# Building the first tile's repeated rows by TensorE with 0/1 matrices in place of 18 transfers, in a DLRM kernel on 8 cores

## The chip, the cores and the metric

The kernel runs on the 8 cores of one Trainium2 chip, each with 256 of the 2048 batch rows and no exchange between them. The metric is the device time of one launch in microseconds, which is that of the slowest core. Times inside an execution are counted from the start of a core's span.

## The reference

```python
x = stack(tbl_i[ids[:, i]] for i in range(39))       # (B, 39, 16), float32
h = x
for i in range(3):                                    # W_i: (39 * Fk, 128), Fk = 39, 64, 64
    out = relu(einsum('bfd,bgd,fgs->bsd', x, h, W_i.reshape(39, Fk, 128)) + b_i)
    if i != 2: h, direct = out[:, :64], out[:, 64:]
    else:      direct = out
    outs.append(direct)
z = sum(concat(outs, axis=1), axis=-1)                # (B, 256)
y = relu(relu(concat(z, dense_ctx) @ W_top1 + b_top1) @ W_top2 + b_top2) @ W_top3
```

Each of the three interaction layers multiplies every field by every row of h, element by element, and contracts the products with a weight matrix.

## The kernel before

**Tiles.** A core's 256 rows are cut into 9 tiles: tile 0 and the last of 16 rows, the others of 32. A tile has COLS = 16 times its rows as columns, 256 or 512, and the fields as partitions. Tile 0 is short so that its layers start early.

**How x gets into place.** GpSimd gathers table rows (L399), several fields at a time (5 gathers for tile 0, 10 for a full tile). Stores (L391) write them field by field into x_rows in device memory. There every field is a row of COLS words, and 20 fields are repeated behind the 39 (the wrap, L437, a copy within device memory; for tile 0 ScalarE stores these rows itself from the gathered ones). From x_rows SyncE loads three forms:

- x_base (L446): the 39 fields three times, 117 partitions. One buffer, used for one tile after the other. ScalarE copies it into a PSUM bank (copy_x, L746), which is the second factor of layer 0.
- x_pairs (L452): 7 chunks of 117 partitions, the fields shifted by 0 to 20 places, the first factor of layer 0. The first chunks and the rest have a semaphore each.
- x_wide (L458): 10 slots of 128 partitions, each of four fields 32 times, the first factor of layers 1 and 2. A ring of two, tile 1 in the second buffer. In that buffer W1 and W2 also stand raw at the start, until their high and low parts are made.

**A layer.** VectorE makes the products of a unit of 1 to 4 chunks (L570). A "full" unit goes to TensorE in float32 (L656). For "pool" and "own" units ScalarE rounds the products (z_hi, L755), and GpSimd or VectorE subtracts for the low part (z_lo, L367). TensorE contracts both (L645, L633). EARLY_LO is the number of the first pool units whose low part VectorE makes; GpSimd waits for them before it goes on to its own. ScalarE evicts h of the next layer to PSUM, 32 partitions at a time (finish, L776).

**The order.** VectorE goes through layer 1 of tile j, layer 0 of tile j + 1, layer 2 of tile j, and so on. Layer 0 of tile 0 stands ahead of all and has units of its own (the last entry of PLAN), which are all full. In ScalarE's list copy_x(j + 1) stands ahead of the seventh round of layer 1 of tile j:

```python
                for i, u in enumerate(split_units(1)):
                    if i == COPY_X_AT and j < LAST:      # COPY_X_AT = 6
                        copy_x(j + 1)
                    ...
                    round_z(j, 1, u)
```

TensorE does the same list of layers. Ahead of layer 0 of tile 0 it has WARM_UP = 5 matmuls of 256 columns (L710).

**SyncE's list** is one queue of transfers in a fixed order. At the start it is: ids, store tile 0, base, pairs and wide rows of tile 0 (the wide rows in three parts of four transfers), store and wrap of tile 1, store of tile 2, base and pairs of tile 1, wide rows of tile 1 once the weights are made, wrap of tile 2, the weights of the top layers (load_top, L469 to L473). load_base(1) waits until the products of tile 0's layer 0 are made.

Of the kernel before, what the change touches and what calls it, by code (L numbers as in the profile page):

```python
# [24 lines left out]
F32 = mybir.dt.float32  # L25
# [51 lines left out]
    ((2, "full"), (3, "full"), (2, "full")),  # L77
# [7 lines left out]
EARLY_LO = 2  # L85
# [69 lines left out]
FIRST_ENDS = sorted({min(c1 for _, _, c1 in units(1) if 3 * c1 >= i * X_SLOTS) for i in range(1, 4)})  # L155
FIRST_WIDE = list(zip([0] + FIRST_ENDS[:-1], FIRST_ENDS))

# [53 lines left out]
def wrap_parts(j):  # L211

    n = GATHER_FIELDS[j]
    parts = [(FIELDS, 0, WRAP // n, n), (FIELDS + WRAP // n * n, WRAP // n, 1, WRAP % n)]
    return [part for part in parts if part[3]]

# [6 lines left out]
STORES = [len(store_parts(j)) + (0 if j else len(wrap_parts(j))) for j in range(TILES)]  # L224

def build(nc, t):
    with ExitStack() as ctx:
        def sb(name, shape, dt=F32):
            return ctx.enter_context(nc.sbuf_tensor(name, shape, dt))  # L230
# [26 lines left out]
        tower = sb("tower", [P, 2, ROWS])  # L257

# [4 lines left out]
        stage = x_wide[:, 1, :]  # L263
# [21 lines left out]
        spare, late = h_bank[h_place(LAST, X_AGAIN)], h_bank[h_place(LAST, H2_A)]  # L285
        top1_bank = (acc0[:, 0:ROWS], acc0[:, ROWS:2 * ROWS], spare[:, 0:ROWS], spare[:, ROWS:2 * ROWS])
# [18 lines left out]
        base_loaded = sem("x_base_loaded")  # L305
        first_pairs_loaded = sem("first_pairs_loaded")
        pairs_loaded = sem("x_pairs_loaded")
        first_wide_loaded = [sem(f"first_wide_loaded{i}") for i in range(len(FIRST_WIDE))]
# [24 lines left out]
        def wide_of(j, t0, t1):  # L333

            return chunks_of(x_wide[:, j % WIDE_RING, :], j, t0, t1)

# [57 lines left out]
        def _(pool):  # L394
# [9 lines left out]

            pool.wait_ge(ids_loaded, 16)
# [19 lines left out]
        def _(sp):  # L425
# [29 lines left out]
            def load_wide(j, t0, t1, done):  # L455

                for q in range(QUARTERS):
                    sp.dma_start(wide_of(j, t0, t1)[q * QUARTER:(q + 1) * QUARTER],  # L458
                                 window(j, q * X_SLOTS, [[0, QUARTER]], t0, t1)).then_inc(done, 16)
# [26 lines left out]
            for j in range(LAST):  # L486
                if j == 0:
                    store_fields(2)
# [4 lines left out]
                if j == 0:  # L493
                    wait_weights(sp, (1, 2))
                else:
                    wait_z_made(sp, j - 1, 2)
                load_wide(j + 1, 0, X_SLOTS, wide_loaded[(j + 1) % WIDE_RING])
                if j + 2 < TILES:
                    if j:
                        store_fields(j + 2)  # L500
                    wait_stored(j + 2)
                    wrap_rows(j + 2)
                if j == 0:
                    load_top()
# [5 lines left out]
        def _(dve):  # L510
# [21 lines left out]

            weights_lo(0)
            weights_lo(1)
            weights_lo(2, end=len(W2_FIRST_UNITS))

            def products(j, layer, owed=None):
# [3 lines left out]
                for u, c0, c1 in units(p):  # L541
                    if layer == 0 and c0 == first_pairs(j):
                        dve.wait_ge(pairs_loaded, 16 * PAIR_GROUPS * (j + 1))
                    for part, (first_slot, end) in enumerate(FIRST_WIDE):
                        if j == 0 and layer == 1 and c0 == first_slot:
                            dve.wait_ge(first_wide_loaded[part], 16 * QUARTERS)
# [28 lines left out]

            def sum_tile(source, k, j):
# [14 lines left out]
            dve.wait_ge(x_again_made, 1)  # L591
            dve.wait_ge(first_pairs_loaded, 16 * PAIR_GROUPS)
            products(0, 0)

            for j in range(TILES):
# [5 lines left out]
                if j < LAST:  # L601
                    dve.wait_ge(first_pairs_loaded, 16 * PAIR_GROUPS * (j + 2))
                    dve.wait_ge(x_again_made, j + 2)
                    owed = products(j + 1, 0, owed)
# [11 lines left out]
        def _(pe):  # L616
            def contract(j, layer, acc, between=None):
# [31 lines left out]
                def whole(u, c0, c1, final):  # L649
# [3 lines left out]
                    for c in range(c0, c1):  # L653
                        r, w = operands(c)
                        w_of = w_full[layer][r, w, :] if p != FIRST else w_raw[0][r, c, :]
# [7 lines left out]
                for i, (part, u) in enumerate(order):  # L663
                    if between and i == len(order) * 3 // 4:
                        between()
                    steps[part](*units(p)[u], final=((part, u) == order[-1]))

# [39 lines left out]

            pe.wait_ge(x_stored[0], 16 * STORES[0])
# [3 lines left out]
            contract(0, 0, acc0)  # L712
# [27 lines left out]
        def _(act):  # L740
# [91 lines left out]
            copy_x(0)  # L832
# [89 lines left out]
```

## Time and profile before

| | |
|---|---|
| time, median of 3 runs | 394.64 us (394.31 to 395.92) |
| the profiled execution: its own time | 394.96 us |
| its span (core 1, the slowest) | 393.3 us |
| medians of the spans of cores 0 to 3 and 4 to 7 | 391.7 and 383.2 us |
| busy: TensorE, VectorE, ScalarE, GpSimd | 327.5, 281.2, 244.7, 258.8 us |
| DMA traffic | 42.89 MB, mean 109 GB/s |

The page of the profile is of the slowest core. A busy share is an average over the whole span. In the first 20 us no layer is computed, from there to about 70 us tile 0 goes through its three layers, and behind that a full tile takes about 39 us.

### The profile page before, as it was taken

What the parts mean: (1) busy time and instruction counts of PE and PEld (TensorE: products, weight loads), DVE (VectorE), ACT (ScalarE), POOL (GpSimd) and SP (SyncE); (2) the same over time, 40 slices, a digit from 0 to 9 for tenths busy, and PEclk for the clock granted to TensorE, in tenths of its full rate; (3) what the DMA queues carried; (4) which work ended last, traced back from release to release, by engine and by line L of the source; (5) the groups of instructions that cost most, each with busy time, mean ns of one, the idle gap of its engine ahead of it and who ended that gap; (6) DMA issues with size and microseconds to landing.
All of it is one profiled execution on the core that took longest, in us unless ns stands there. A gap on an engine that the chain in (4) does not pass through costs nothing.

```text
span 393.3 us, 4945 instructions; the slowest of 8 cores (381.9 to 393.3 us)
## 1 busy us (share of the span) xinstructions
PE 327.5 (83%) x1201; PEld 215.4 (55%) x1201; DVE 281.2 (72%) x299; ACT 244.7 (62%) x368; POOL 258.8 (66%) x181
## 2 busy tenths in 40 slices
PE   0054284979989999999999999999999999799997
PEld 0033272746645665566556555655565556468696
DVE  0321476579788978897889788979897988597420
ACT  0610734865787578657865886588658864875722
POOL 4774064778888888887898878765865476446320
PEclk9985596899999999999999999999999999899997
DMA  7754489999479562946293629371923050000000
GB/s 182 192 86 104 74 190 209 207 181 209 75 161 213 105 136 67 209 77 144 56 220 65 155 45 224 60 157 40 233 42 101 16 119 2 0 0 2 2 0 2
DMA packets 22945, 42.89 MB, mean 109 GB/s; under 512 B 15445, under 2 KB 17710, under 8 KB 20818
## 3 DMA queue, kind: packets, MB, share of 16 engines
q1 hardware_dynamic: 18934, 38.45, 45.4%
q0 software_dynamic: 2560, 0.66, 3.4%
q10 hardware_dynamic: 1423, 3.46, 3.0%
q8 instruction: 11, 0.18, 0.2%
q14 instruction: 17, 0.14, 0.1%
HBM read 41.89 MB, written 0.97 MB: 109 GB/s over the span
## 4 chain that ended last, share of the span: by engine, by line
PE 38%; ACT 25%; issue 15%; DVE 8%; DMA 7%; SPq 5%; ACTq 0%; POOL 0%; DVEq 0%; POOLq 0%
PE bank L656 16%; PE bank L645 13%; ACT bank L776 12%; ACT z_hi_pool L755 7%; PE bank L633 7%; DVE z_pool L570 6%; ACT z_hi_own L755 4%; DMA x_pairs<-x_rows 3%; DMA embedding_rows<-in_tables,table_row 2%; SPq L458 2%; SPq L452 2%; ACT direct L766 2%; PE bank L692 1%; DVE z_own L570 1%; DMA x_rows<-embedding_rows 1%
## 5 line engine op out<-in xcount | busy, mean ns | idle before, releaser
L367 POOL TENSOR_TENSOR z_lo_pool<-z_pool,z_hi_pool 128x1024 fp32r<-128x1024 f32 (+4 forms) x96 | 181.7, 1899 | 85.9 <-ACT z_hi_pool L755 77.5
L656 PE MATMUL bank<-z_full,w_full 128*128 128x512 f32 (+6 forms) x318 | 134.5, 559 | 0.0
L755 ACT ACTIVATE z_hi_pool<-z_pool 128x1024 fp32r<-128x1024 f32 (+4 forms) x98 | 83.5, 860 | 74.7 <-DVE z_pool L570 69.0
L776 ACT ACTIVATE bank<-bank,b 32x512 f32<-32x512 f32 (+1 forms) x144 | 86.1, 598 | 35.6 <-remote 17.9
L570 DVE TENSOR_TENSOR z_pool<-x_wide,bank 128x1024 f32<-128x1024 f32 (+2 forms) x90 | 84.2, 952 | 20.7 <-ACT bank L776 20.7
L399 POOL DMA_INDIRECT embedding_rows<-in_tables,table_row x80 | 76.6, 957 | 30.0 <-DVE z_lo_pool L367 14.4
L656 PEld LDWEIGHTS bank<-z_full,w_full 128*128 128x128 f32 (+3 forms) x318 | 61.0, 194 | 46.3 <-issue 41.4
L645 PE MATMUL bank<-z_hi_pool,w_hi 128*128 128x512 f32 (+5 forms) x169 | 72.5, 433 | 15.1 <-ACT z_hi_pool L755 14.2
L570 DVE TENSOR_TENSOR z_full<-x_wide,bank 128x1536 f32<-128x1536 f32 (+5 forms) x45 | 70.6, 1569 | 3.4 <-PE bank L656 3.4
L367 DVE TENSOR_TENSOR z_lo_own<-z_own,z_hi_own 128x1024 fp32r<-128x1024 f32 (+4 forms) x53 | 50.3, 949 | 31.3 <-ACT z_hi_own L755 31.2
L645 PE MATMUL bank<-z_hi_pool,w_lo 128*128 128x512 f32 (+5 forms) x169 | 62.7, 375 | 0.0
L633 PE MATMUL bank<-z_lo_pool,w_hi 128*128 128x512 f32 (+5 forms) x169 | 60.5, 426 | 0.3 <-POOL z_lo_pool L367 0.3
L645 PE MATMUL bank<-z_hi_own,w_hi 128*128 128x512 f32 (+3 forms) x88 | 35.1, 402 | 20.9 <-ACT z_hi_own L755 20.9
L645 PEld LDWEIGHTS bank<-z_hi_pool,w_hi 128*128 128x128 f32 (+2 forms) x169 | 32.5, 192 | 35.7 <-issue 31.6
L570 DVE TENSOR_TENSOR z_own<-x_wide,bank 128x1024 f32<-128x1024 f32 (+2 forms) x45 | 41.1, 914 | 9.3 <-ACT bank L776 9.3
L755 ACT ACTIVATE z_hi_own<-z_own 128x1024 fp32r<-128x1024 f32 (+4 forms) x53 | 42.5, 803 | 6.9 <-DVE z_own L570 5.3
L633 PEld LDWEIGHTS bank<-z_lo_pool,w_hi 128*128 128x128 f32 (+2 forms) x169 | 31.3, 189 | 15.0 <-issue 10.8
L645 PEld LDWEIGHTS bank<-z_hi_pool,w_lo 128*128 128x128 f32 (+2 forms) x169 | 32.8, 194 | 7.7 <-issue 3.6
L645 PEld LDWEIGHTS bank<-z_hi_own,w_hi 128*128 128x128 f32 (+1 forms) x88 | 17.1, 194 | 32.0 <-issue 29.9
L645 PE MATMUL bank<-z_hi_own,w_lo 128*128 128x512 f32 (+3 forms) x88 | 33.1, 379 | 0.0
L633 PE MATMUL bank<-z_lo_own,w_hi 128*128 128x512 f32 (+3 forms) x88 | 26.9, 370 | 0.0
L570 DVE TENSOR_TENSOR z_full<-x_pairs,bank 117x1536 f32<-117x1536 f32 (+2 forms) x11 | 15.5, 1408 | 10.7 <-issue 10.7
(38 smaller groups left out, 157.5 us busy)
## 6 DMA issues: line engine op xcount, KB each, us to landing
x_wide<-x_rows SPq DMA_DIRECT2D x28, 640.0 KB
x_pairs<-x_rows SPq DMA_DIRECT2D x21, 390.0 KB
x_pairs<-x_rows SPq DMA_DIRECT2D x21, 156.0 KB
x_wide<-in_W ACTq DMA_DIRECT2D x2, 1280.0 KB
x_base<-x_rows SPq DMA_DIRECT2D x21, 78.0 KB
embedding_rows<-in_tables,table_row POOLq DMA_INDIRECT x80
x_wide<-x_rows SPq DMA_DIRECT2D x4, 320.0 KB
x_pairs<-x_rows SPq DMA_DIRECT2D x6, 195.0 KB
```

Source lines behind the costliest of these rows:

```text
L367: eng.tensor_tensor(lo[r], z_of(kind, n)[r, m, cols], hi[r].bitcast(F32), ALU.subtract).then_inc(lo_made[kind], 1)
L399: pool.indirect_dma_start(out=rows[:, j % AHEAD, g * DIM:(g + 1) * DIM], out_offset=None, in_=t["tables"], in_offset=bass.IndirectOffsetOn ...
L452: sp.dma_start(chunks_of(x_pairs, j, c0, c1)[g * FIELDS:(g + 1) * FIELDS], window(j, shift(0, g), [[COLS[j], FIELDS]], c0, c1)).then_inc(d ...
L458: sp.dma_start(wide_of(j, t0, t1)[q * QUARTER:(q + 1) * QUARTER], window(j, q * X_SLOTS, [[0, QUARTER]], t0, t1)).then_inc(done, 16)
L570: nc.vector.tensor_tensor(out, fields, by, ALU.mult).then_inc(made[kind], 1)
L633: ins = nc.tensor.matmul(acc[:, cols], w_of[r, w, :], z[r, c - c0, :], start=False, stop=(final and c == c1 - 1))
L645: nc.tensor.matmul(acc[:, cols], part[layer][r, w, :], z_hi[kind][r, n % HI_RING[kind], c - c0, cols], start=(c == 0 and part is w_hi), st ...
L656: ins = nc.tensor.matmul(acc[:, cols], w_of, z_full[r, n % FULL_RING, c - c0, cols], start=(c == 0), stop=(final and c == c1 - 1))
L692: ins = nc.tensor.matmul(top2_bank[m][:, cols], wt2[:, k, m * P:(m + 1) * P], act1[:, k, cols], start=(k == 0), stop=(k == steps - 1))
L755: nc.scalar.activation(z_hi[kind][r, n % HI_RING[kind], m, 0:COLS[j]], z_of(kind, n)[r, m, 0:COLS[j]], ACT.Copy).then_inc(hi_made[kind], 1)
L766: nc.scalar.activation(direct01[half, j % 2, cols], acc[HALF:P, cols], ACT.Relu, bias=bias[HALF:P, :]).then_inc(done, 1)
L776: nc.scalar.activation(h[q * QUARTER:(q + 1) * QUARTER, cols], acc[src, cols], ACT.Relu, bias=bias[src, :]).then_inc(done, 1)
```

## The change

Tile 0's pairs and wide rows are no longer loaded. TensorE makes them from x_base: a matmul with a 0/1 matrix of 39 x 117 or 39 x 128 repeats each base row at the partitions that want it, into PSUM. The matrices come from an iota (GpSimd), a square and two comparisons (VectorE). VectorE multiplies the pairs out of PSUM by x_base. The wide rows are copied to x_wide, groups 0 and 1 of two slots by ScalarE, groups 2, 3 and 4 by VectorE. ScalarE's stores of tile 0's wrap and its copy_x(0) fall away. W1 and W2 stand raw in `top` in place of x_wide's second buffer, so wide rows of tile 1 can be loaded at once. SyncE's order is new: store, wrap, pairs and wide rows of tile 1 come first, then base rows of tile 1, store of tile 2, load_top, and the wrap of tile 2. Layer 0 of tile 0 has four units of 2, 2, 2 and 1 chunks, and EARLY_LO is 4 in place of 2.

```diff
-    ((2, "full"), (3, "full"), (2, "full")),
+    ((2, "full"), (2, "full"), (2, "full"), (1, "full")),
-EARLY_LO = 2
+EARLY_LO = 4
+SPREAD_SLOTS = 2
+SPREADS = X_SLOTS // SPREAD_SLOTS
+SPREAD_BY_ACT = 2
...
-        stage = x_wide[:, 1, :]
+        stage = top[:, :]
...
+        pairs_bank = (h_bank[0], h_bank[1], acc2, h_bank[2])
+        spread_bank = (z_own[:, 0, :], z_own[:, 1, :], acc1[:, :], h_bank[2][:, :], acc2[:, :])
...
# GpSimd, first of its list
+            nc.gpsimd.iota(distance[:, :], [[2, X_ROWS]], base=-FIELDS, channel_multiplier=-2,
+                           allow_small_or_imprecise_dtypes=True).then_inc(distance_made, 1)
# SyncE
             load_base(0)
-            load_pairs(0)
-            for part, (t0, t1) in enumerate(FIRST_WIDE):
-                load_wide(0, t0, t1, first_wide_loaded[part])
             store_fields(1)
             wait_stored(1)
             wrap_rows(1)
+            sp.wait_ge(x_wrapped, 16)
+            load_pairs(1)
+            load_wide(1)
+            wait_z_made(sp, 0, 0)
+            sp.wait_ge(wide_spread, SPREADS)
+            load_base(1)
+            store_fields(2)
+            wait_weights(sp, (1, 2))
+            load_top()
+            wait_stored(2)
+            wrap_rows(2)
# VectorE, behind the addition to W0
+            dve.wait_ge(distance_made, 1)
+            nc.vector.tensor_tensor(distance[:, :], distance[:, :], distance[:, :], ALU.mult
+                                    ).then_inc(distance_made, 1)
+            dve.wait_ge(distance_made, 2)
+            row = distance[:, :]
+            nc.vector.tensor_scalar(to_pairs[:, :, :, :], ..., float(FIELDS * FIELDS), None, ALU.is_equal)
+            nc.vector.tensor_scalar(to_wide[:, :, :, :], ..., float(FIELDS * FIELDS), None, ALU.is_equal)
# VectorE, layer 0 of tile 0
-            dve.wait_ge(x_again_made, 1)
-            dve.wait_ge(first_pairs_loaded, 16 * PAIR_GROUPS)
-            products(0, 0)
+            for u, c0, c1 in units(FIRST):
+                dve.wait_ge(pairs_spread, u + 1)
+                ...
+                nc.vector.tensor_tensor(z_full[...], fields, by, ALU.mult).then_inc(made["full"], 1)
+            copy_spread(SPREAD_BY_ACT)
# VectorE, in products(0, 1): the copies of groups 3 and 4 stand ahead of the units that use them
+                    if j == 0 and layer == 1 and c0 < X_SLOTS:
+                        groups = -(-c1 // SPREAD_SLOTS)
+                        dve.wait_ge(spread_copied["act"], min(groups, SPREAD_BY_ACT))
+                        while spreads_owed and spreads_owed[0] < groups:
+                            copy_spread(spreads_owed.pop(0))
+                        if groups > SPREAD_BY_ACT:
+                            dve.wait_ge(spread_copied["dve"], groups - SPREAD_BY_ACT)
# TensorE
+            pe.wait_ge(same_field_made, 2)
             pe.wait_ge(x_stored[0], 16 * STORES[0])
             (the five warm-up matmuls)
-            contract(0, 0, acc0)
+            pe.wait_ge(base_loaded, 16 * PAIR_GROUPS)
+            spread_pairs(0)
+            spread_pairs(1)
+            spread_wide(0)
+            spread_pairs(2)
+            contract_first(0)
+            spread_wide(1)
+            spread_pairs(3)
+            contract_first(1)
+            spread_wide(2)
+            contract_first(2)
+            contract_first(3)
+            spread_wide(3)
+            spread_wide(4)
# ScalarE
-            for part in wrap_parts(0):
-                wait_first_gathers(act, part)
-                store_part(act, 0, part).then_inc(x_stored[0], 16)
-            copy_x(0)
+            for i in range(SPREAD_BY_ACT):
+                act.wait_ge(wide_spread, i + 1)
+                nc.scalar.activation(spread_slots(i), spread_bank[i], ACT.Copy).then_inc(spread_copied["act"], 1)
```

spread_pairs(u) is one matmul of 256 columns a chunk with K = 39 rows, spread_wide(i) two of them (slots 2i and 2i + 1), contract_first(u) the contraction of unit u with the raw W0, one matmul a chunk. spread_wide(3) and (4) wait until all four products are made.

## Rows read from the trace of the kernel before

**Rows 1.** Spans and mean granted clock of the cores.

```profile
core 1: 393.3 us, clock 0.951
...
core 4: 383.5 us, clock 0.959
```

**Rows 2.** Timeline of core 1, head: start us, us, engine, line, operation, what, [idle before].

```profile
18.95 4.60 PE L710 MATMUL bank<-z_pool 117*128 117x256 f32 x10 [18.95 <-DMA x_rows<-embedding_rows]
19.42 2.94 SPq L446 DMA_DIRECT2D x_base<-x_rows  x3
...
22.37 0.94 POOL L399 DMA_INDIRECT embedding_rows<-in_tables,table_row  x1 [0.27 <-issue]
23.09 8.01 SPq L452 DMA_DIRECT2D x_pairs<-x_rows  x6
23.19 0.39 ACT L746 ACTIVATE bank<-x_base 117x256 f32<-117x256 f32 x1 [2.24 <-DMA x_base<-x_rows]
...
25.57 0.69 DVE L570 TENSOR_TENSOR z_full<-x_pairs,bank 117x512 f32<-117x512 f32 x1 [4.50 <-issue]
...
31.82 10.28 SPq L458 DMA_DIRECT2D x_wide<-x_rows  x12
...
32.89 4.60 PE L656 MATMUL bank<-z_full,z_pool 117*128 117x256 f32 x10 [5.18 <-issue]
...
41.50 3.63 ACT L776 ACTIVATE bank<-bank,b 32x256 f32<-32x256 f32 x8 [17.92 <-remote]
42.20 1.08 SPq L391 DMA_DIRECT2D x_rows<-embedding_rows  x2
...
45.18 0.57 SPq L437 DMA_DIRECT2D x_rows<-x_rows  x1
...
47.12 1.33 SPq L446 DMA_DIRECT2D x_base<-x_rows  x3
```

**Rows 3.** Timelines of core 1, copy_x(1), tile 1's pairs and the mark.

```profile
53.06 0.60 ACT L746 ACTIVATE bank<-x_base 117x512 f32<-117x512 f32 x1 [0.99 <-DMA x_base<-x_rows]
...
56.29 1.21 DVE L570 TENSOR_TENSOR z_pool<-x_pairs,bank 117x1024 f32<-117x1024 f32 x1
...
62.69 1.23 DVE L570 TENSOR_TENSOR z_own<-x_pairs,bank 117x1024 f32<-117x1024 f32 x1 [5.19 <-DMA x_pairs<-x_rows]
...
66.90 1.02 DVE L570 TENSOR_TENSOR z_pool<-x_wide,bank 128x256 f32<-128x256 f32 x2 [0.18 <-ACT bank L776]
...
94.60 1.21 DVE L570 TENSOR_TENSOR z_pool<-x_pairs,bank 117x1024 f32<-117x1024 f32 x1
```

**Rows 4.** Timelines of core 4, the same stretch.

```profile
25.75 1.10 PE L656 MATMUL bank<-z_full,z_pool 117*128 117x256 f32 x4 [1.60 <-DVE z_full L570]
...
29.01 1.02 SPq L391 DMA_DIRECT2D x_rows<-embedding_rows  x2
...
34.33 3.62 ACT L776 ACTIVATE bank<-bank,b 32x256 f32<-32x256 f32 x8 [10.40 <-PE bank L656]
35.21 0.57 SPq L437 DMA_DIRECT2D x_rows<-x_rows  x1
...
38.62 1.18 SPq L446 DMA_DIRECT2D x_base<-x_rows  x3
...
44.93 0.60 ACT L746 ACTIVATE bank<-x_base 117x512 f32<-117x512 f32 x1
...
48.69 1.21 DVE L570 TENSOR_TENSOR z_pool<-x_pairs,bank 117x1024 f32<-117x1024 f32 x1
...
53.11 1.23 DVE L570 TENSOR_TENSOR z_own<-x_pairs,bank 117x1024 f32<-117x1024 f32 x1 [3.21 <-DMA x_pairs<-x_rows]
...
57.31 1.02 DVE L570 TENSOR_TENSOR z_pool<-x_wide,bank 128x256 f32<-128x256 f32 x2 [0.18 <-ACT bank L776]
```

**Rows 5.** Core 4: a last gather in the chain; a wrap's copy, KB, us to landing.

```profile
34.95 2.46 DMA embedding_rows<-in_tables,table_row
...
x_rows<-x_rows SPq DMA_DIRECT2D x1, 40.0 KB, 2.4
```

**Rows 6.** Stretches of cores 4 and 1: busy times, clock, DMA share, GB/s.

```profile
40.00:65.00 25.00, 20.82 (x84) 15.72 (x85) 18.47 (x28) 13.70 (x27) 15.98 (x15) 0.77 0.92 192
...
48.00:74.00 26.00, 18.97 (x76) 14.03 (x76) 16.45 (x26) 12.36 (x24) 15.14 (x14) 0.74 0.90 183
```

More of the change, by code:

```diff
@@ L208, in store_parts @@
     return [part for part in parts if part[3]]
[L211 to L215, printed above, removed]
 def in_slot(j, counts):
@@ L223 @@
 LATER_GATHERS = [0] + GATHERS[1:]
-STORES = [len(store_parts(j)) + (0 if j else len(wrap_parts(j))) for j in range(TILES)]
+STORES = [len(store_parts(j)) for j in range(TILES)]
 def build(nc, t):
@@ L485, in _ @@
             wrap_rows(1)
-            for j in range(LAST):
-                if j == 0:
-                    store_fields(2)
+            sp.wait_ge(x_wrapped, 16)
[9 more added lines that the diff above has]
+            wrap_rows(2)
+            for j in range(1, LAST):
                 wait_z_made(sp, j, 0)
@@ L535, in _ @@
             weights_lo(2, end=len(W2_FIRST_UNITS))
+            spreads_owed = list(range(SPREAD_BY_ACT + 1, SPREADS))
             def products(j, layer, owed=None):
@@ L542, in products @@
                     if layer == 0 and c0 == first_pairs(j):
[L543 to L546, printed above, removed]
+                        dve.wait_ge(pairs_loaded, 16 * PAIR_GROUPS * j)
+                    if j == 0 and layer == 1 and c0 < X_SLOTS:
[5 more added lines that the diff above has]
+                            dve.wait_ge(spread_copied["dve"], groups - SPREAD_BY_ACT)
                     if j and layer == 1 and c0 == 0:
@@ L654, in whole @@
                         r, w = operands(c)
-                        w_of = w_full[layer][r, w, :] if p != FIRST else w_raw[0][r, c, :]
+                        w_of = w_full[layer][r, w, :]
                         ins = nc.tensor.matmul(acc[:, cols], w_of,
@@ L666, in contract, with spread_pairs, spread_wide, contract_first @@
                     steps[part](*units(p)[u], final=((part, u) == order[-1]))
+            def spread_pairs(u):
+                _, c0, c1 = units(FIRST)[u]
+                for c in range(c0, c1):
+                    ins = nc.tensor.matmul(pairs_bank[u][0:PAIR_ROWS, (c - c0) * COLS[0]:(c - c0 + 1) * COLS[0]],
+                                           to_pairs[:, c, :, :].rearrange("k g f -> k (g f)").bitcast(F32), x_base[0:FIELDS, 0:COLS[0]], start=True, stop=True)
+                ins.then_inc(pairs_spread, 1)
+            def spread_wide(i):
+                if i >= 3:
+                    pe.wait_ge(made["full"], unit_no(0, 0, 3) + 1)
+                for t in range(i * SPREAD_SLOTS, (i + 1) * SPREAD_SLOTS):
+                    k = t - i * SPREAD_SLOTS
+                    ins = nc.tensor.matmul(spread_bank[i][:, k * COLS[0]:(k + 1) * COLS[0]],
+                                           to_wide[:, t, :, :].rearrange("k q r -> k (q r)").bitcast(F32), x_base[0:FIELDS, 0:COLS[0]], start=True, stop=True)
+                ins.then_inc(wide_spread, 1)
+            def contract_first(u):
+                _, c0, c1 = units(FIRST)[u]
+                n = unit_no(0, 0, u)
+                pe.wait_ge(made["full"], n + 1)
+                for c in range(c0, c1):
+                    r = slice(0, pair_rows(c))
+                    ins = nc.tensor.matmul(acc0[:, 0:COLS[0]], w_raw[0][r, c, :],
+                                           z_full[r, n % FULL_RING, c - c0, 0:COLS[0]],
+                                           start=(c == 0), stop=(c == PAIR_CHUNKS - 1))
+                ins.then_inc(used["full"], 1)
             def top_layer1(part):
```

57 lines of the change are left out of this document (40 added, 17 removed).

## The prediction

> **What bounds the kernel now.** I read the spans of the cores first, then the first 70 us of the slowest core, then the same stretch of a core of the other die, and last the DMA traffic by stretches. The launch ends with its slowest core. Core 1 takes 393.3 us, core 4, of the other die, 383.5 [rows 1]. The reader is to see that the whole gap is opened in the head. A good mark is the first layer-2 product of tile 0. It starts at 66.90 us on core 1 [rows 3] and at 57.31 on core 4 [rows 4]. From there to the end it is 393.3 - 66.9 = 326.4 us on core 1 and 383.5 - 57.3 = 326.2 on core 4. So everything behind the mark is a constant, and the question is only when the slowest core reaches the mark.
>
> Two things hold the mark today. **First, layer 0 of tile 0.** TensorE ends its warm-up at 18.95 + 4.60 = 23.55, then waits for loads and products, and ends its last five chunks at 32.89 + 4.60 = 37.5 [rows 2]. ScalarE begins to evict only at 41.50, 4 us later, though it had nothing else to do. SyncE is issuing the 18 transfers all this time: six of pairs in 8.01 us and twelve of wide rows in 10.28. On core 4 the eviction starts at 34.33 [rows 4]. What delays core 1's die I can't tell from these rows. **Second, the pairs of tile 1.** SyncE comes to the store of tile 1 only at 42.20, so it copies the wrap at 45.18 and issues base rows at 47.12 [rows 2]. VectorE then starts on tile 1's pairs at 56.29, but its next product, which needs the second part, starts at 62.69. The first would have let it go after 1.13 us (the pitch of such products: 1.21 us less their overlap), so it stood 5.3 us for the transfer [rows 3]. On core 4 the same comparison is 48.69 + 1.13 against 53.11: 3.3 us [rows 4].
>
> **The change part by part.**
>
> *Removed:* 18 transfers, two stores of wrapped rows by ScalarE (its weights start sooner, nothing waits for them) and copy_x(0), 0.39 us [rows 2].
>
> *Matrices.* The iota on GpSimd (39 x 59) stands before its wait for the ids, in idle time; even 3 us of it would be hidden. VectorE makes 0/1 matrices of 819 and 1280 elements a partition. A 1024-element product takes 1.21 us [rows 3], so about 2.6 us together with the small square, behind the addition to W0. TensorE needs them only at its warm-up at 18.95. I count 0; the upper bound, if that cover is gone, is 2.6.
>
> *Layer 0 of tile 0 anew.* TensorE has 20 matmuls of 256 columns up to the end of contract_first(3): 7 for pairs, 6 for wide rows, 7 for the contraction. One costs 4.60 / 5 = 0.92 us as in the warm-up. Behind the warm-up four records (two matmuls) took 1.10 us on core 4, so 0.55 each [rows 4]. The difference is the clock level (1.2 or 2.4 GHz). Base rows have landed at 23.19, where copy_x(0) starts [rows 2], so TensorE goes on without a gap. At 0.55: 23.55 + 11.0 = 34.6. At 0.92: 23.55 + 18.4 = 42.0. VectorE's four products lie beside it, 0.69 us each for 512 columns [rows 2]. I take 34.6 as the engine doesn't pause after its warm-up, and ScalarE's start 34.7 (41.50 before, 34.33 on core 4).
>
> *Layer 1 of tile 0* gets three copies of 128x512 (0.7 us each) on VectorE, one ahead of it, and two more low parts (EARLY_LO 4), some 1.1 us: +2.5 us. From ScalarE's first eviction to copy_x(1) it is 53.06 - 41.50 = 11.6 us on core 1 (1 us of it waiting) and 44.93 - 34.33 = 10.6 on core 4 [rows 2, 3, 4]. So copy_x(1) would be reached at 34.7 + 10.6 + 2.5 = 47.8.
>
> *The moved loads.* Here the change puts a wait where there was none. SyncE's new order is: base(0), store(1), wrap(1), pairs(1), wide(1), and only then base(1), as x_base is a single buffer which the spreads still read. base(1) is what copy_x(1) needs, and it stands in SyncE's queue behind 6 + 4 transfers.
>
> - The last gather of tile 1 starts at 22.37 [rows 2]; one lands 2.46 us after its start [rows 5]: 24.8.
> - store(1): 42.20 to the wrap's issue at 45.18, 3.0 us [rows 2]: 27.9 with its own issue. The wrap lands after 2.4 [rows 5], so pairs(1) are issued at 30.4.
> - base + pairs are, by their shapes, 3 x (78 + 156 + 390) KB = 1.92 MB. On core 4 they were issued from 38.62 and VectorE went on at 53.11: 14.5 us. On core 1 47.12 to 62.69: 15.6 [rows 2, 3, 4].
> - wide(1) is 4 x 640 KB = 2.62 MB. In the stretch with base, pairs, wide rows and the top's weights a core moved 192 GB/s (core 4) and 183 (core 1) [rows 6]: 13.7 and 14.3 us.
>
> The order within the 4.54 MB has changed, not the sum, so base(1) lands at 30.4 + 14.5 + 13.7 = 58.6 at core 4's durations, and at 30.4 + 15.6 + 14.3 = 60.3 at core 1's. That is over 10 us behind the 47.8 at which ScalarE wants it. That transfers of one queue wait for those ahead is seen on core 4: two small stores issued at 29.01, behind the twelve wide ones, let the wrap go at 35.21, after 6.2 us [rows 4], where core 1's with nothing ahead took 3.0. The Trainium skill says the same ("DMA: Bandwidth & Descriptors", Queues, rings and completion order): each DMA engine takes the descriptors of a ring in order. By that rule wide(1), though needed 30 us later, blocks base(1) fully; the trace agrees with the 6.2 us above.
>
> *From base(1) to the mark.* Behind copy_x(1) ScalarE still has two rounds of layer 1, VectorE the product that waits for a low part, its weights, two pair products, and ScalarE a round and four evictions. On core 4 from 44.93 to 57.31 less the 3.3 of waiting: 9.1 us. On core 1 53.06 to 66.90 less 5.3: 8.5 [rows 3, 4]. TensorE idles meanwhile and will be at 1.2 GHz when it goes on; I add 0.5 (bounds 0 and 2: the eight full matmul records behind the wait are four matmuls at 0.37 more each). Mark: 58.6 + 9.6 = 68.2 at the one end, 60.3 + 9.0 = 69.3 at the other. I take the first, as the tile's rows no longer share the queue with tile 0's; both stay in the range.
>
> *Behind the mark:* tile 2's base and pairs. load_top now waits for the weights' low parts (about 62), but the queue is empty by then, its 1.1 MB take 6 us, and pairs(2), 10 to 15 us more, are there by about 85. VectorE takes them 27.7 us behind the mark (94.60 - 66.90 [rows 3]), at 95.8. Hidden, with 10 us to spare. GpSimd starts on tile 3's rows a few us later, hidden as well. 0.
>
> **The sum.** The mark goes from 66.9 to 68.2 on the slowest core, +1.3 us. Against the profiled execution (span 393.3, its own time 394.96) that is a span of 394.6 and a time of 396.3 us. The median of the runs shown is 394.64, 0.3 lower: 395.9, 0.3% above it. All eight cores end within a few us of each other, as the base rows hold them all, and core 4's die loses the most: 57.3 to about 68, +11 us.
>
> **The rivals.**
>
> *A: base rows are not late.* If small transfers get through, or wide(1) is faster than its row says, the mark is set by the compute chain: from ScalarE's start 34.7, 57.31 - 34.33 - 3.3 + 2.5 = 22.2 us: 56.9. The span is 56.9 + 326.3 = 383.2, the time, 1.3 above the span as the median is now, 384.6, 2.5% faster. For it: the 18 transfers really leave the head, and core 1 no longer waits to 41.50. Against it: the 6.2 us of the store. base(1)'s landing decides: at 57.3 the mark is where it was, below 55.3 the kernel is faster by over 0.5%.
>
> *B: the slow issue of core 1's die stays.* SyncE's issues there took 8.01 / 6 = 1.3 us each for the pairs against 1.33 / 3 = 0.44 for base rows on the same core at 47.12 [rows 2], and an eviction started 4 us after its matmul. If it lasts, store, wrap and the first pairs are each 1 us late, and pairs(1) end 3 to 4 us later: the mark is at 71.6, the time 399.3, 1.2% slower; from 0.7 us late it is slower by over 0.5%. For it: gathers run to 35 us as before. Against it: far fewer transfers are in the air.
>
> *C: TensorE stays at 1.2 GHz.* Layer 0 ends at 42.0, copy_x(1) is reached at 55.2, still before base(1): it changes nothing alone. Together with A the mark is 64.3 and the time 392.0.
>
> *D: behind the mark* pairs(2) come late, as load_top and the wrap of tile 2 are now between. It needs over 10 us; each us above costs one: 398 for 2 late.
>
> **How the numbers follow.** The likeliest, base(1) behind wide(1), gets 0.48; its own range is 393 to 398, and most of it is within 0.5% (2 us, about what a measurement of this kernel can tell from no change): 0.10 faster, 0.28 same, 0.10 slower. A gets 0.15, all faster. B 0.25: 0.05 same, 0.20 slower. C 0.05, half faster and half same. D 0.07: 0.02 same, 0.05 slower. That is 0.27 faster, 0.38 same and 0.35 slower. The predicted time is 395.9. The range reaches down towards A to 389 (base rows some 7 us earlier) and up past B's 399.3 to 400; outside stay most of A and the worst of B and D, under 0.2.
>
> **What the profile of the changed kernel would show.** Right: ScalarE's copy of the second x_base starts at 57 to 61 us after some 10 us of idle released by the transfer of x_base; the mark at 67 to 70 on every core; the dies' spans within 4 us; pairs of tile 1 never waited for; span minus mark still 326. The step on layer 0 is right if ScalarE's first eviction starts at 34 to 36. Wrong: x_base waited for less than 3 us (A), SyncE's issues of tile 1 at over 1 us each (B), or another distance from the mark to the end (D).

## The result and the profile after

| | before | after |
|---|---|---|
| time, median of 4 runs each | 394.48 us (392.91 to 395.92) | 400.87 us (399.56 to 405.15) |
| ratio, 95% interval | | 1.0151 (1.0103 to 1.0199) |
| the profiled execution: its own time, span of the slowest core | 394.96, 393.3 (core 1) | 400.69, 399.1 (core 5) |
| median spans of cores 0 to 3, 4 to 7 | 391.7, 383.2 | 392.1, 396.0 |
| TensorE busy | 327.5 us | 342.2 us |

The kernel became 1.5% slower. I had said 395.9 us, 389 to 400, so the time lies just outside the range. For two experiments below no ratio is given, as one die stood over 1% above the other in nearly every launch; they stand with their medians. A die here is cores 0 to 3 (die 0) or 4 to 7 (die 1); a hand-off is the signal by which one engine lets another go on.

The spans of the cores after the change answer [rows 1].

```profile
core 1: 395.5 us, clock 0.939
...
core 5: 399.1 us, clock 0.938
```

The timeline of core 1, after, answers [rows 2, 3]. Columns: start us, us, engine, line, operation, what, count, idle time before it and what ended it.

```profile
23.22 2.02 PE L717 MATMUL bank<-x_base,z_hi_own 39*117 39x256 f32 x8
...
24.48 0.69 DVE L636 TENSOR_TENSOR z_full<-bank,x_base 117x512 f32<-117x512 f32 x1 [5.92 <-PE bank L717]
...
26.99 2.07 PE L738 MATMUL bank<-z_full,z_pool 117*128 117x256 f32 x4
29.00 2.07 PE L727 MATMUL z_own<-x_base,z_hi_own 39*128 39x256 f32 x4
...
31.61 2.63 SPq L467 DMA_DIRECT2D x_pairs<-x_rows  x6
...
34.28 3.48 SPq L473 DMA_DIRECT2D x_wide<-x_rows  x4
...
38.88 3.63 ACT L865 ACTIVATE bank<-bank,b 32x256 f32<-32x256 f32 x8 [7.12 <-PE bank L738]
...
42.57 1.23 SPq L461 DMA_DIRECT2D x_base<-x_rows  x3
...
60.45 0.60 ACT L835 ACTIVATE bank<-x_base 117x512 f32<-117x512 f32 x1 [9.25 <-DMA x_base<-x_rows]
...
70.00 1.02 DVE L603 TENSOR_TENSOR z_pool<-x_wide,bank 128x256 f32<-128x256 f32 x2 [1.18 <-ACT bank L865]
```

Here is the wait I forecast: copy_x(1) stands 9.25 us for base rows, which land at 60.45 (58.6 to 60.3 said). The mark is at 70.00, and from there to the end it is 325.5 us. The other three cores of its die wait 4.6 to 6.1 us. But this core is not the slowest. Core 5, of the other die:

```profile
23.05 1.98 PE L717 MATMUL bank<-x_base,z_hi_own 39*117 39x256 f32 x8
...
24.87 1.02 PE L727 MATMUL z_own<-x_base,z_hi_own 39*128 39x256 f32 x4
...
31.72 7.27 SPq L467 DMA_DIRECT2D x_pairs<-x_rows  x6
32.56 0.69 DVE L636 TENSOR_TENSOR z_full<-bank,x_base 117x512 f32<-117x512 f32 x1 [13.89 <-remote]
...
33.40 2.04 PE L738 MATMUL bank<-z_full,z_pool 117*128 117x256 f32 x4 [6.64 <-issue]
...
41.31 1.29 DVE L636 TENSOR_TENSOR z_full<-bank,x_base 117x512 f32<-117x512 f32 x2 [8.05 <-remote]
41.36 1.08 ACT L920 ACTIVATE x_wide<-z_own 128x512 f32<-128x512 f32 x2 [22.80 <-remote]
...
49.15 3.62 ACT L865 ACTIVATE bank<-bank,b 32x256 f32<-32x256 f32 x8 [6.71 <-PE bank L738]
...
61.48 0.60 ACT L835 ACTIVATE bank<-x_base 117x512 f32<-117x512 f32 x1
...
71.54 1.02 DVE L603 TENSOR_TENSOR z_pool<-x_wide,bank 128x256 f32<-128x256 f32 x2 [0.18 <-ACT bank L865]
```

copy_x(1) waits for nothing here. The time is lost in layer 0. The spreads of the first two units of pairs run from 23.05 to 25.03, as on core 1, but VectorE's first product starts at 32.56 instead of 24.48, some 8.5 us late. The second waits for nothing but its own spread (pairs_spread of 2), which ended by 25.03, and starts at 41.31 after 8.05 us of idle: 16.3 us late. ScalarE's first copy of wide rows starts at 41.36, for a spread that ended by 25.89. Only the third product also needs a contraction, which ended at 33.40 + 2.04 = 35.4, and it runs right behind the second. So it is the spreads' own hand-offs out of TensorE that come late. The other way they were prompt: VectorE's first product ended at 33.25, and its contraction started at 33.40. The transfers of pairs were issued at 7.27 / 6 = 1.2 us each against 0.44 on core 1. The first eviction is at 49.15 against 38.88. In the profile before it was die 0 that issued slowly [rows 2]; in this launch it is die 1.

The other new thing is TensorE's clock. Windows of core 1, after: stretch, its length, busy us (count) of PE, PEld, DVE, ACT and POOL, granted clock, DMA share, GB/s.

```profile
18.00:27.00 9.00, 8.31 (x27) 6.04 (x27) 1.94 (x4) 1.04 (x3) 7.00 (x8) 0.99 0.22 27
27.00:40.00 13.00, 13.00 (x28) 8.26 (x28) 1.81 (x3) 1.67 (x4) 7.27 (x8) 0.50 0.68 102
```

TensorE is busy for 13.00 of 13 us and yet granted 0.50, the level of 1.2 GHz: a matmul of 256 columns takes 1.0 us instead of 0.5. On core 2 it takes nearly that (3.76 / 4 = 0.94 us) from the first spread on:

```profile
22.95 3.76 PE L717 MATMUL bank<-x_base,z_hi_own 39*117 39x256 f32 x8
```

### The profile page after: what moved, and what is told of

Its sections match the earlier page's. It is cut to its first block, busy times and chain, and to the rows that moved or that the text cites. A ratio compares the mean times of both kernels' runs of the same rounds, so it can differ in the third digit from the quotient of the medians.

```text
span 399.1 us, 5018 instructions; the slowest of 8 cores (391.1 to 399.1 us)
## 1 busy us (share of the span) xinstructions
PE 342.2 (86%) x1235; PEld 225.7 (57%) x1235; DVE 286.2 (72%) x308; ACT 245.2 (61%) x369; POOL 257.5 (65%) x180
## 4 chain that ended last, share of the span: by engine, by line
PE 40%; ACT 28%; issue 13%; DVE 10%; another core or an unknown queue 5%; DMA 2%; ACTq 1%; DVEq 0%
PE bank L701 16%; ACT bank L865 13%; PE bank L690 13%; ACT z_hi_pool L844 8%; PE bank L678 7%; DVE z_pool L603 6%; ACT z_hi_own L844 4%; ACT direct L855 2%; DMA z_pool<-in_W_mirror 2%; PE bank L767 2%; PE bank L738 1%; PE bank L754 1%; DVE tower L616 1%; DVE z_own L603 1%
## 5 line engine op out<-in xcount | busy, mean ns | idle before, releaser
L380 POOL TENSOR_TENSOR z_lo_pool<-z_pool,z_hi_pool 128x1024 fp32r<-128x1024 f32 (+4 forms) x94 | 179.7, 1918 | 78.8 <-ACT z_hi_pool L844 71.1
L690 PE MATMUL bank<-z_hi_pool,w_hi 128*128 128x512 f32 (+5 forms) x169 | 73.5, 439 | 14.1 <-ACT z_hi_pool L844 13.0
L690 PE MATMUL bank<-z_hi_pool,w_lo 128*128 128x512 f32 (+5 forms) x169 | 63.6, 380 | 0.0
L844 ACT ACTIVATE z_hi_own<-z_own 128x1024 fp32r<-128x1024 f32 (+4 forms) x53 | 42.5, 803 | 3.1 <-DVE z_own L603 1.5
L678 PEld LDWEIGHTS bank<-z_lo_pool,w_hi 128*128 128x128 f32 (+2 forms) x169 | 31.4, 191 | 16.6 <-issue 12.3
L786 PE MATMUL bank<-z_pool 117*128 117x256 f32 x10 | 3.9, 563 | 19.2 <-DMA x_rows<-embedding_rows 19.2
```

The costliest lines, as they stand in the source:

```text
L380: eng.tensor_tensor(lo[r], z_of(kind, n)[r, m, cols], hi[r].bitcast(F32), ALU.subtract).then_inc(lo_made[kind], 1)
L678: ins = nc.tensor.matmul(acc[:, cols], w_of[r, w, :], z[r, c - c0, :], start=False, stop=(final and c == c1 - 1))
L690: nc.tensor.matmul(acc[:, cols], part[layer][r, w, :], z_hi[kind][r, n % HI_RING[kind], c - c0, cols], start=(c == 0 and part is w_hi), st ...
L844: nc.scalar.activation(z_hi[kind][r, n % HI_RING[kind], m, 0:COLS[j]], z_of(kind, n)[r, m, 0:COLS[j]], ACT.Copy).then_inc(hi_made[kind], 1)
```

## The experiments

Three suspects: the queue order, the late hand-offs on one die, the clock. One profile can't part them, so the experiments take them away one by one and together. Time ratios are against the kernel before, run in turns on the same chip.

**Base rows ahead of wide rows.**

```diff
             load_pairs(1)
-            load_wide(1)
             wait_z_made(sp, 0, 0)
             sp.wait_ge(wide_spread, SPREADS)
             load_base(1)
+            load_wide(1)
```

> The changed kernel with one edit: SyncE issues tile 1's base rows ahead of tile 1's wide rows (still behind its pairs, in the one buffer, so still after the last spread). On the undisturbed cores of the changed kernel copy_x(1) stood 9.25 us for x_base (core 1) and the mark was at 70.0; on core 5 it did not wait for x_base, and the mark was at 71.5. Theory Q (the queue order is the whole loss): copy_x(1) starts without a wait at about 51 us on clean cores, the mark goes from 70 to about 61, the slow cores come down too, and the launch takes 388 to 391 us, 1% faster than the kernel before. Theory S (the cores of one die get late hand-offs out of TensorE and slow transfer issues, and they set the launch by themselves): clean cores come down to a mark of 61, the slow die stays at 69 to 71, and the launch stays at 397 to 401 us. Between them no number above 0.5% of 400.

398.64 us, ratio 1.0105 (1.0044 to 1.0166). Spans of the cores:

```profile
core 3: 395.9 us, clock 0.987
core 4: 380.0 us, clock 0.973
core 5: 386.2 us, clock 0.964
```

VectorE's first products on core 3; then TensorE's first contraction on core 4, and the same on core 5:

```profile
31.76 0.69 DVE L636 TENSOR_TENSOR z_full<-bank,x_base 117x512 f32<-117x512 f32 x1 [13.64 <-issue]
40.50 0.69 DVE L636 TENSOR_TENSOR z_full<-bank,x_base 117x512 f32<-117x512 f32 x1 [8.05 <-remote]
```

```profile
26.06 1.13 PE L738 MATMUL bank<-z_full,z_pool 117*128 117x256 f32 x4
```

```profile
27.58 2.07 PE L738 MATMUL bank<-z_full,z_pool 117*128 117x256 f32 x4
```

copy_x(1) waits for base rows on no core. One die fell to 380.0 to 389.9 us, the other stayed at 392.0 to 395.9 with the same late hand-offs, and the launch with it: theory S. Core 4 kept the high clock (1.13 us for four records) and core 5 did not (2.07); their first evictions are at 32.39 and 39.47, their marks at 54.65 and 61.51.

**Base rows in a buffer of their own.** load_base(1) stands ahead of load_pairs(1) with no wait for the spreads.

> As the kernel with base rows first, but tile 1's base rows have a buffer and a semaphore of their own and SyncE issues them ahead of the pairs, with no wait for the spreads; wide rows follow the pairs at once. With base rows first the launch took 398.6 us: one die's spans fell to 380 to 390, the other's stayed at 392 to 397. Theory S (late hand-offs out of TensorE and slow issues on one die bound the launch): 397 to 400 us again, as nothing of layer 0 changes, and the good die stays at 380 to 390. Rival W (what holds the slow die is SyncE's wait for the spreads, which puts its base and wide rows late): 393 to 395 us.

399.41 us, ratio 1.0140 (1.0063 to 1.0217); undisturbed die 386.4 to 389.5, the other 392.3 to 397.4. SyncE's wait for the spreads was not what held the slow cores.

**117 rows in the spreads**, on top of that. The 0/1 matrices cover all 117 partitions of x_base, with zeros below; the output is the same.

```diff
-        distance = sb("distance", [FIELDS, X_ROWS])
+        distance = sb("distance", [PAIR_ROWS, X_ROWS])
-            nc.gpsimd.iota(..., base=-FIELDS, ...)
+            nc.gpsimd.iota(..., base=0, ...)
# both comparisons, and words[0:PAIR_ROWS, ...] for both matrices
-                                    float(FIELDS * FIELDS), None, ALU.is_equal
+                                    0.0, None, ALU.is_equal
# both kinds of spread
-                                           x_base[0:FIELDS, 0:COLS[0]], start=True, stop=True)
+                                           x_base[0:PAIR_ROWS, 0:COLS[0]], start=True, stop=True)
```

> As the kernel with the own buffer, and the spreads contract all 117 partitions of x_base instead of 39 (the matrices have zeros in the further rows), with the same number of matmuls and columns. On core 5 of the kernel with base rows first the matmuls went from 0.5 us to 1.0 us each at 27.6 us though TensorE had no gap, on core 4 they stayed at 0.5, and the first evictions stand at 39.5 and 32.4. Rival G (the clock falls whatever the matmuls are): the evictions of the good die stay at 39 to 42 on most cores and the time within 0.5% of the kernel with the own buffer.

397.97 us. Core 0's TensorE; its windows; and the second window of core 0 in the kernel with 39 rows (own buffer):

```profile
24.94 1.03 PE L728 MATMUL z_own<-x_base,z_hi_own 117*128 117x256 f32 x4
...
28.82 1.03 PE L739 MATMUL bank<-z_full,z_pool 117*128 117x256 f32 x4
```

```profile
18.00:27.00 9.00, 8.77 (x28) 7.19 (x29) 1.63 (x4) 0.72 (x2) 6.80 (x8) 1.00 0.19 27
27.00:40.00 13.00, 9.28 (x42) 7.67 (x40) 5.92 (x11) 7.29 (x17) 7.39 (x8) 0.90 0.72 127
```

```profile
27.00:40.00 13.00, 13.00 (x28) 7.87 (x27) 1.81 (x3) 1.33 (x4) 7.54 (x8) 0.50 0.71 119
```

Theory R holds: all four undisturbed cores stay at 0.5 us a matmul, evict from 32.1 to 33.0 and span 378.7 to 381.2 us, 8 less than with 39 rows. The launch hardly moves, as the other die stays at 392 to 396; its first evictions are at 44.6 to 48.0, where 39 rows had 44.3 to 49.0. With 39 rows the low level is the rule, with exceptions. Count, over all profiles here, the cores of undisturbed dies and, in the kernels further down that hold tile 2's gathers, all cores: with 39 rows 2 of 32 kept 0.5 us a matmul to the end of layer 0, with 117 rows 28 of 28.

**Product places of their own**, on the kernel with base rows first: VectorE no longer waits for a contraction ahead of products 3 and 4.

```diff
-                if n >= FULL_RING:
-                    dve.wait_ge(used["full"], n + 1 - FULL_RING)
+                k = n % 2 * 2
-                nc.vector.tensor_tensor(z_full[r, n % FULL_RING, 0:c1 - c0, 0:COLS[0]], fields, by, ALU.mult
+                nc.vector.tensor_tensor(z_full[r, n // 2, k:k + c1 - c0, 0:COLS[0]], fields, by, ALU.mult
```

> The kernel with base rows first, and the four pair products of tile 0 lie in four different places of z_full, so that VectorE no longer waits for TensorE's contraction ahead of products 3 and 4: two hand-offs out of TensorE less in the chain. Theory S (each hand-off out of TensorE costs several us on the slow die): on its cores the waits of 8 us ahead of product 3 and 1.5 ahead of product 4 go, the first eviction comes 3 to 6 us sooner (38 to 45), the launch takes 393 to 396 us. On the good die nothing changes, as TensorE has no gap there: evictions at 32 to 42. Rival W (something else holds the slow die): 397 to 400.

398.64 us, as without it. The expectation missed, as its premise did: the 8 us stood ahead of the second product, which in the changed kernel too waited for its spread alone. With two waits for the contraction less, core 5 still starts its second to fourth product together at 40.92 after 8.03 us, and its eviction is at 48.76. Cores 4 and 6 evict at 43.4 and 42.6, where the own-buffer kernel had 48.5 and 44.3. Leaving two hand-offs out helps a core here and there, not the slowest.

**Tile 2's gathers held**, on the kernel with base rows first.

```diff
             for j in range(AHEAD):
+                if j == 2:
+                    pool.wait_ge(wide_spread, SPREADS)
                 gather(j, range(GATHERS[j]))
```

> The kernel with base rows first, and GpSimd's ten gathers of tile 2 wait until all spreads are done. In each trace so far the slow issues (0.70 to 0.73 us or twice that instead of 0.32 to 0.45) on the four cores of one die last from about 19.5 to 41 us, and GpSimd's gathers run to 36. Theory D (the gathers make issues and hand-offs of that die slow): the slow stretch ends at about 30, a few us behind the last gather of tile 1; the slow cores' first evictions go from 44 to 49 down to 38 to 42, their spans from 392 to 397 down to 388 to 391, and the launch takes 391 to 394 us. Rival T (the stretch has another cause): it lasts to 41 as before and the launch stays at 397 to 400. Held too long, the gathers could make tile 2's rows or GpSimd's low parts late on the good die by a few us.

398.68 us, ratio 1.0104 (1.0054 to 1.0154). Core 5 with the gathers held, then core 5 without (the own-buffer kernel, same chip):

```profile
29.66 2.62 SPq L469 DMA_DIRECT2D x_pairs<-x_rows  x6
...
27.98 1.29 DVE L638 TENSOR_TENSOR z_full<-bank,x_base 117x512 f32<-117x512 f32 x2 [8.91 <-PE bank L719]
30.97 0.69 DVE L638 TENSOR_TENSOR z_full<-bank,x_base 117x512 f32<-117x512 f32 x1 [1.70 <-PE bank L740]
```

```profile
35.22 5.82 SPq L470 DMA_DIRECT2D x_pairs<-x_rows  x6
...
31.64 0.69 DVE L637 TENSOR_TENSOR z_full<-bank,x_base 117x512 f32<-117x512 f32 x1 [13.49 <-issue]
41.16 0.69 DVE L637 TENSOR_TENSOR z_full<-bank,x_base 117x512 f32<-117x512 f32 x1 [8.83 <-issue]
```

Theory D holds for the head: issues are back at 0.44 us, and the disturbed die evicts from 37.7 to 42.4 instead of 44.3 to 49.0. The launch did not follow (391 to 394 expected): copy_x(1) to mark is now 14 to 16 us there, not 9.7 to 10.1. At the low clock the spreads end at 41 to 46, the gathers start only then, and VectorE waits up to 5.7 us for a low part once more.

**All three put right**: own buffer, 117 rows, gathers held; then the product places on top.

> The kernel with the own buffer for tile 1's base rows and 117 rows in the spreads, and tile 2's ten gathers held until the spreads are done. With 117 rows the good die's spans were 379 to 383 in every launch and the other die's 392 to 397; with the gathers held (39 rows) the slow issues ended and the first evictions of the disturbed die came at 38 to 42 instead of 44 to 49, but GpSimd then was late with its low parts and gave 5 us back. Theory (clock and gathers are two separate losses, and they add): TensorE stays at 0.5 us a matmul on all cores, spreads are done at 34 to 38, the gathers end at 46 to 51, first evictions at 32 to 36 on both dies, spans 380 to 388, the launch at 386 to 391 us, 1 to 2% faster than the kernel before. Rival (the late gathers cost what they bring): marks at 60 and more by GpSimd's low parts, the launch at 393 to 397.

> As the kernel with 117 rows and held gathers, and the four pair products in four places of z_full, without the waits for TensorE ahead of products 3 and 4. If hand-offs are no longer slow, this brings at most the 1.9 and 1.5 us by which products 3 and 4 waited on the good die, and less if TensorE is the longer of the two: 0 to 1.5 us below the kernel without it. If the disturbed die still hands over late, 2 to 4 us.

387.28 us, ratio 0.9832 (0.9800 to 0.9864), and 388.26, 0.9848 (0.9818 to 0.9879). The first launch's time was as expected. Core 0 of the first, then core 5 (the profiled launch itself took 394.02 us, as cores 2 and 3, at a mean clock of 0.90, took 336 to 337 us behind the mark; up to the mark they are like core 0):

```profile
31.96 3.62 ACT L871 ACTIVATE bank<-bank,b 32x256 f32<-32x256 f32 x8 [2.86 <-PE bank L741]
44.28 0.60 ACT L841 ACTIVATE bank<-x_base 117x512 f32<-117x512 f32 x1
54.34 1.02 DVE L606 TENSOR_TENSOR z_pool<-x_wide,bank 128x256 f32<-128x256 f32 x2 [0.18 <-ACT bank L871]
```

```profile
46.75 0.94 POOL L414 DMA_INDIRECT embedding_rows<-in_tables,table_row  x1 [0.27 <-issue]
...
50.12 0.42 DVE L382 TENSOR_TENSOR z_lo_pool<-z_pool,z_hi_pool 128x256 fp32r<-128x256 f32 x1 [3.86 <-remote]
```

All cores of the first evict at 31.8 to 33.2 us. Die 1 loses 3 to 4 us between copy_x(1) and the mark, in a stall of VectorE (3.86 us on core 5) while the last of the held gathers runs; that the gathers cause it is likely but not shown. The product places bring nothing: the first evictions stay at 31.7 to 33.3, with ScalarE waiting 2.86 us for TensorE in both.

**Each missing alone.** The kernel of 387.28 us with the changed kernel's own order and one buffer (wide rows ahead of base rows), and with 39 rows:

> The changed kernel with its own order of transfers (tile 1's wide rows ahead of its base rows, one buffer), 117 rows in the spreads and tile 2's gathers held. It takes the two other losses away and leaves the queue order, so it measures the mechanism of the prediction alone: base rows land at 57 to 61 us, copy_x(1) waits 10 us and more for them on every core, marks at 66 to 70 on both dies, the launch at 392 to 397 us, 5 to 9 us above the same kernel with base rows first. Rival (the order of the queue costs nothing once the rest is in order): within 1 us of that kernel.

> The fastest kernel so far (own buffer, held gathers, 117 rows; 387.3 us) with 39 rows in the spreads again, and nothing else changed: the price of the clock by itself. Theory R: TensorE falls to 1.0 us a matmul at about 27 us, the spreads are done 5 us later, the gathers start 5 us later, and marks come 6 to 8 us later: spans 386 to 393, the launch at 392 to 396 us. Rival G (the clock was not it): within 1 us of 387.3.

Wide rows first: 396.36 us, ratio 1.0052 (1.0024 to 1.0080), 9.1 us above. Core 1:

```profile
30.15 2.62 SPq L469 DMA_DIRECT2D x_pairs<-x_rows  x6
32.81 2.87 SPq L475 DMA_DIRECT2D x_wide<-x_rows  x4
33.23 3.62 ACT L867 ACTIVATE bank<-bank,b 32x256 f32<-32x256 f32 x8 [2.86 <-PE bank L740]
...
59.30 0.60 ACT L837 ACTIVATE bank<-x_base 117x512 f32<-117x512 f32 x1 [13.77 <-DMA x_base<-x_rows]
...
68.50 1.02 DVE L605 TENSOR_TENSOR z_pool<-x_wide,bank 128x256 f32<-128x256 f32 x2 [0.83 <-ACT bank L867]
```

All eight cores wait 12.1 to 15.9 us for base rows, the marks are at 65.8 to 69.5, and the spans 391.0 to 395.4. 39 rows: 398.25 us, 1.0096 (1.0065 to 1.0128), 11.0 above and over the 392 to 396 expected: on cores 0, 1 and 7 the matmuls take 0.9 to 1.0 us from the first spread on and the first eviction is at 42.5 to 42.7, on the others at 38.6 to 40.2, and from copy_x(1) to the mark it is 11.3 to 15.1 us instead of 9.7 to 14.1, as the gathers wait for later spreads.

| base first | 117 rows | gathers held | time |
|---|---|---|---|
| no | no | no | 400.87 |
| yes | no | no | 398.64, own buffer 399.41 |
| yes | yes | no | 397.97 |
| yes | no | yes | 398.25, one buffer 398.68 |
| no | yes | yes | 396.36 |
| yes | yes | yes | 387.28 |

The rows come from four chips, on which the kernel before took 393.5 to 394.7 us, so 1 us between two rows says little. 117 rows alone and held gathers alone were not run in the changed kernel's own order. Each of the three losses, left in alone, holds the launch at 396 or more, since the launch ends with the core that loses most. That is why removing the forecast wait by itself gave 2 us.

**The kernel before, with its order changed.** First tile 1's store and wrap ahead of tile 0's wide rows; then instead the gathers of tile 2 held until layer 0 is contracted; then both, with the store of tile 2 behind tile 1's base rows and pairs.

> The kernel before with one edit: tile 1's store and wrap stand between tile 0's pairs and tile 0's wide rows in SyncE's list. Nothing of the spreads. It tells how much of a gain is order alone. In the kernel before, tile 1's pairs were 5.3 us late on core 1 (product at 62.69) and 3.3 us on core 4. If the queue's order is what made them late: base rows are issued about 4 us sooner (43 instead of 47 us on core 1), the wait shrinks by 3 to 5 us, the mark goes from 66.9 to 62 to 64, and the launch takes 390 to 392 us. If the moved store delays tile 0's wide rows so that layer 1 of tile 0 waits for them, it gives 1 to 3 us of that back. Rival: what is late on the slow die is the hand-off at 41.50, so the time stays within 0.5% of 394.5.

> The kernel before with one edit: tile 2's ten gathers wait until TensorE has contracted tile 0's layer 0. It has no spreads. In the kernel before, the first eviction stood at 41.5 on core 1 and 34.3 on core 4, and die 0's spans were 8 us above die 1's. Theory D (gathers slow the issues and hand-offs of one die, whatever the kernel): core 1's issues come back to 0.4 us from about 28 us on, its eviction comes at 34 to 37, the dies' spans come within 4 us of each other, and the launch takes 386 to 391 us unless GpSimd's low parts are late by the gathers' 12 us (then 391 to 395). Rival: the gap of 8 us between the dies stays.

> The kernel before, without spreads, with the order put right as far as it goes: tile 1's store and wrap ahead of tile 0's wide rows, tile 2's ten gathers held until layer 0 of tile 0 is contracted, and the store of tile 2 behind tile 1's base rows and pairs (with the gathers held and the store in its old place, SyncE stood for it and base rows came 8 to 9.5 us late: 400.6 us). It asks whether the spreads bring anything that order alone doesn't. Theory L (the 18 transfers share the queue with tile 1's, so its pairs are late by 5 to 6.5 us even on an undisturbed die, as in the kernel with the early store): evictions at 33 to 36 on both dies, marks at 59 to 62, the launch at 388 to 391 us, 1 to 3 us above the spreads at the high clock (387.3). Rival (the spreads bring nothing): 387 us or less.

The first took 392.57 us, ratio 0.9958 (0.9929 to 0.9986): between the 390 to 392 expected and the rival, whose bound it just meets. The marks of the disturbed die came at 60.1 to 64.1 instead of 63.4 to 66.9. The undisturbed die lost 3 us (its median span 386.4 instead of 383.2), its pairs now waited for 5.7 to 7.2 us behind the wide rows. The second took 400.62, 1.0166 (1.0134 to 1.0198): the expectation missed. The head did get better (evictions at 32.6 to 35.8 on both dies), but the store of tile 2 stood for its gathers ahead of base rows:

```profile
33.76 0.57 SPq L439 DMA_DIRECT2D x_rows<-x_rows  x1
46.95 1.03 SPq L391 DMA_DIRECT2D x_rows<-embedding_rows  x2
48.07 1.32 SPq L448 DMA_DIRECT2D x_base<-x_rows  x3
...
51.09 0.60 ACT L748 ACTIVATE bank<-x_base 117x512 f32<-117x512 f32 x1 [7.57 <-DMA x_base<-x_rows]
```

With the store moved, the third took 391.02, 0.9903 (0.9867 to 0.9940), marks at 55.1 to 60.1. Its reason missed: tile 1's pairs were waited for 1.1 us at most, not 5 to 6.5. So order and held gathers alone give 1.0%, and with the spreads at the high clock it is 1.5 to 1.7%. Where the rest comes from isn't shown to be the head: against the kernel of 388.26 us the median mark is 1.4 us later (58.0, 56.6), and from mark to end it is 1.5 us more (328.4, 326.9).

## Why the prediction was wrong

| | said | core 1 | core 5 | wide first, 117 rows, held: core 1 |
|---|---|---|---|---|
| pairs(1) issued | 30.4 | 31.61 | 31.72 | 30.15 |
| first eviction | 34.7 | 38.88 | 49.15 | 33.23 |
| copy_x(1) wanted | 47.8 | 51.20 | 61.48 | 45.53 |
| copy_x(1) runs | 58.6 to 60.3 | 60.45 | 61.48 | 59.30 |
| mark | 68.2 | 70.00 | 71.54 | 68.50 |
| mark to end | 326.4 | 325.5 | 327.6 | 326.9 |
| time of the launch | 395.9 | 400.87 | | 396.36 |

**The moved loads: right on the cores that waited.** The order pairs, wide, base put core 1's base rows at 60.45 us. From the issue of pairs to there it took 28.8 us for 4.54 MB, 28.2 said. The last column shows the mechanism with the other two losses taken away: 396.36 against my 395.9, all eight cores waiting.

**Layer 0 of tile 0 anew: this step failed.** It gave ScalarE's start as 34.7 on every core: "VectorE's four products lie beside it", and "I take 34.6 as the engine doesn't pause after its warm-up." It was 38.9 to 42.0 on die 0 and 43.8 to 49.4 on die 1. The larger part is the hand-offs, for which the sum has no term. On core 5 the first two came 8.5 and 16.3 us late while the gathers ran, and the change hangs layer 0 on them, where before it hung on transfers. TensorE, which waited for the products, did pause: 6.64 us ahead of its first contraction. Core 5's eviction is 10.3 us behind core 1's, and it wants copy_x(1) at 61.48, when its own base rows are there: the slowest core no longer saw the wait I had counted. The smaller part is the clock: without a pause it fell at 27 us, 4.2 us on core 1. I had that as rival C, with 0.05 and "nothing alone", which holds on a core that waits for base rows; on the disturbed die 117 rows by themselves brought the latest first eviction 1 us.

**Rival B had the place and not the price.** It said the disturbance stays and charged it to the transfers, 3 to 4 us of late pairs. Issues were indeed slow (1.2 us each), but nobody waited for those pairs; the price was in the hand-offs. Its 399.3 was 1.6 short. It also tied the disturbance to core 1's die; it went to the other.

**Rival A's chain was well sized:** from first eviction to mark 22.2 said, 22.4 measured on core 0 of the 387.28 us kernel. **The mark to the end** held for most cores; on core 5 it was 1.2 us longer, with the clock at 0.72 from 84 to 96 us. Eviction to copy_x(1) was 12.3 against 13.1. Of the signs I had named, the marks came at 66.7 to 71.5 (67 to 70 said), and tile 1's pairs were indeed never waited for. The time: 394.6 + 3.3 (mark) + 1.2 (behind it) = the span of 399.1.

What stays open: what in the gathers disturbs one die and not the other. Which die it takes seems to go by the chip: in the profiles with the gathers in their old place the disturbed die is the longer, and of the kernel before's launches beside the experiments die 0 was the longer in 16 of 17 on one chip, die 1 in all 46 on three others. In every profile with tile 2's gathers in their old place the slow issues lasted to 36 to 43 us. With them held, the run of slow issues on one die ended by 22 us in the kernels with spreads and by 27 in the two without, where more transfers are issued meanwhile; in one of these it came back on two cores at 39 to 45 us, while the held gathers ran.

## What to carry to other kernels

When work moves from a queue of transfers to a chain of engines, count the hand-offs of the new chain and price each at its worst row on the most disturbed core, not at the clean one; the launch ends with that core. Where a small transfer is needed soon and a large one late, their order in one queue is worth the whole duration of the large one. When several losses lie on different cores, take them away together before judging any: here base rows first gave 2.2 us, and 117 rows or held gathers on top of it 0 to 1.4; all three gave 13.6.

## What the runs showed of the hardware

- 78 more rows of zeros in a matmul's contraction kept the granted clock at 0.90 to 1.00 where 39 rows had 0.50, at the same count and columns. With the gathers held in both kernels, all eight cores' first evictions came 5.6 to 10.8 us sooner (31.8 to 33.2 against 38.6 to 42.7).
- While GpSimd's gathers ran, the four cores of one die issued transfers at 0.70 to 1.45 us instead of 0.32 to 0.45, and hand-offs out of TensorE reached VectorE and ScalarE 8.5 to 16.3 us late (core 5 of the changed kernel). Held gathers brought that die's first evictions from 44.3 to 49.0 down to 37.7 to 42.4. The slow stretch outlasted the last gather's issue (35.5 on core 5 of the own-buffer kernel) by some 5 us.
